# A vision tower kernel: new layout of the patch embedding, one load queue, batch 1's taps behind batch 0's projection

### What does this kernel compute?

```python
xp = pad(x, 8 rows at the end of T, mode='edge')           # x: (2, 64 channels, T=128, V=64)
patches = 16 windows of 16 rows, stride 8, for each v      # 1024 tokens per batch, order (v, window)
h = concat(real, imag of rfft(patches, 'ortho')) @ W.T     # 64 numbers per token
# mixer on layernorm(h): D_INNER 128, 64 states, conv of 4 taps over tokens
xc = silu(causal depthwise conv(x_int) + conv_b); delta = softplus(dl @ W_dt + b_dt)
y = selective_scan(xc, delta, A, B, C, D) * silu(res); h = h + y @ W_out
# feed-forward on layernorm(h): 2 layers, each token group of 32 picks 1 of 16 experts
h = h + ffn(layernorm(h), route_id, ...)
```

### What was edited?

Each batch of x is loaded as two halves of T, one on partitions 0 to 63 and one on 64 to 127, in whole row ranges and with eight rows more (from the other half, or the last row repeated, which GpSimd writes). SyncE's queue carries all loads up to the expert matrices, in the order of the list; GpSimd keeps a few small ones, issued after x of batch 0. A tap is now four matmuls of 64 by 64, one for each half of T and each half of V. The tokens stand as 128 partitions by 512 (two halves of the sequence over each other), so centering, variance and norm are one piece per batch, and the convolution has four taps of 64 rows each. Of batch 1, four taps stand behind batch 0's projection and twelve behind its two step matmuls; the experts follow them. Two constants' layouts, the token weights' 32 smaller matmuls, and the separate buffer of the tail (tl) go with it. Lines of the new and changed parts:

```diff
+XR = T // 2 + STRIDE
+XH = 40
...
+        def load_rows(queue, b):
+            halves = x[b].rearrange("c (h t) v -> h c t v", h=2)
+            queue.dma_start(xs[:, b, 0:XH, :], halves[:, :, 0:XH, :]).then_inc(ld[f"s_x{b}0"], 16)
+            queue.dma_start(xs[:, b, XH:T // 2, :], halves[:, :, XH:T // 2, :]).then_inc(ld[f"s_x{b}1"], 16)
+            queue.dma_start(xs[0:CH, b, T // 2:XR, :], x[b, :, T // 2:XR, :]).then_inc(ld[f"s_x{b}2"], 16)
         @block.sync
         def _(sp):
+            sp.dma_start(dftc[:, :], dft).then_inc(ld["s_dft"], 16)
+            for k in range(4):
+                load_token_weights(sp, k)
+            load_rows(sp, 0)
+            sp.dma_start(cst[:, :], const).then_inc(ld["s_const"], 16)
+            for h in range(2):
+                sp.dma_start(w_in2[64 * h:64 * h + 64, :], w_in).then_inc(ld["s_convw"], 16)
+            sp.dma_start(taps[:, :, :], conv_k.rearrange("(a k) d -> a k d", a=1).broadcast_to([128, KC, DI])
+                         ).then_inc(ld["s_convw"], 16)
+            sp.dma_start(cb[:, :], conv_b.rearrange("(p a) -> p a", a=1)).then_inc(ld["s_convw"], 16)
+            sp.dma_start(wx[:, :], w_x).then_inc(ld["s_attw"], 16)
+            sp.dma_start(wdt[:, :], w_dt).then_inc(ld["s_attw"], 16)
+            sp.dma_start(bdt[:, :], b_dt.rearrange("(p a) -> p a", a=1)).then_inc(ld["s_attw"], 16)
+            load_rows(sp, 1)
+            sp.dma_start(wsh[:, :, :], ws.rearrange("l s h d -> h (l s) d")).then_inc(ld["s_ws"], 16)
             for k in range(2):
-                load_token_weights(sp, k)
-            for b in range(B):
-                for k in range(2):
-                    for h in range(b + 1):
-                        sp.dma_start(xs[CH * h:CH * h + CH, b, 8 * k:8 * k + 8, :], x_v[b, h, :, 8 * k:8 * k + 8, :]
-                                     ).then_inc(ld[f"s_x{b}{k}"], 16)
-                for h in range(b + 1):
-                    sp.dma_start(xlast[CH * h:CH * h + CH, b, :], x[b, :, T - 1, :]).then_inc(ld[f"s_x{b}1"], 16)
-                if b == 0:
-                    sp.dma_start(wsh[:, :, :], ws.rearrange("l s h d -> h (l s) d")).then_inc(ld["s_ws"], 16)
-                    for k in range(2):
-                        sp.dma_start(wi2[:, k, :], wi).then_inc(ld["s_wio"], 16)
...
+            pool.wait_ge(ld["s_x01"], 16)
+            load("s_attv", alog[:, :], a_log)
+            load("s_attv", dpar[:, :], d_par.rearrange("(p a) -> p a", a=1))
+            load("s_attv", wout[:, 0, :], w_out)
             load("s_route", rid[:, :], route.rearrange("(a n) -> a n", a=1))
             load("s_route", ridb[:, :], route.rearrange("(a n) -> a n", a=1).broadcast_to([96, NG]))
...
             pool.memset(seg[:, :, 0:1], 0.0).then_inc(s_setx, 1)
             pool.memset(carry[:, :, :], 0.0).then_inc(s_setx, 1)
+            for b in range(B):
+                pool.wait_ge(ld[f"s_x{b}1"], 16)
+                if b == 0:
+                    pool.wait_ge(s_setx, 2)
+                else:
+                    pool.wait_ge(s_xedge, b)
+                pool.tensor_copy(xs[CH:128, b, T // 2:XR, :], bc(xs[CH:128, b, T // 2 - 1:T // 2, :], [CH, STRIDE, V])
+                                 ).then_inc(s_xedge, 1)
 
             steps = [1]
...
             act.preload_act_table_set("natural_log_exp_and_others")
             weights()
-            tokens(0, 0)
-            tokens(0, 1)
+            tokens(0)
             act.wait_ge(s_set, 1)
-            square(0, 0)
-            square(0, 1)
-            rstd(0, 0)
-            rstd(0, 1)
-            decay_rates()
-            tokens(1, 0)
-            act.wait_ge(ld["s_convw"], 80)
+            square(0)
+            rstd(0)
+            act.wait_ge(ld["s_convw"], 64)
             swish(0)
+            tokens(1)
             softplus(0, 1)
             softplus(0, 0)
-            tokens(1, 1)
+            decay_rates()
+            square(1)
+            rstd(1)
             decay(0)
             rdecay(0)
-            square(1, 0)
-            square(1, 1)
-            rstd(1, 0)
-            rstd(1, 1)
             tail_decay(0)
             general(0)
             swish(1)
...
+            def tokens(b, taps_at, parts):
                 if b == 0:
+                    pe.wait_ge(s_weff, 2)
+                for k in range(3 if max(parts) else 1):
+                    pe.wait_ge(ld[f"s_x{b}{k}"], 16)
+                n, first = NP // 4 * len(parts), NP // 4 * parts[0]
+                for t in taps_at:
+                    if t >= STRIDE and parts[-1] == 1:
+                        pe.wait_ge(s_xedge, b + 1)
+                    for h in range(2):
+                        rows = xs[CH * h:CH * h + CH, b, STRIDE * first + t:STRIDE * (first + n - 1) + t + 1:STRIDE, :]
+                        for w in range(2):
+                            last = mm(half(ps[b][0], h)[64 * w:64 * w + 64, V // 2 * first:V // 2 * (first + n)],
+                                      weff[CH * h:CH * h + CH, t, :], rows[:, :, V // 2 * w:V // 2 * w + V // 2],
+                                      start=t == 0 and first == 0, stop=t == PATCH - 1, skip_group_check=True)
+                if parts[-1] == 1 and taps_at[-1] == PATCH - 1:
+                    last.then_inc(s_tok, 1)
...
+            def centered(b):
+                pe.wait_ge(s_tokA, b + 1)
+                pe.wait_ge(s_tokB, b + 1)
+                if b == 0:
+                    pe.wait_ge(ld["s_const"], 16)
+                else:
+                    pe.wait_ge(s_exc, 8)
+                mm(half(ps[b][1], 0), c_cc, tok[b][:, :], start=True, stop=True).then_inc(s_cc, 1)
+            def variance(b):
+                pe.wait_ge(s_sq, b + 1)
+                mm(half(ps[b][0], 0), c_bd, half(slot(b, K0), 0), start=True, stop=True).then_inc(s_var, 1)
+            def conv(b):
                 pe.wait_ge(s_wconv, 1)
+                pe.wait_ge(s_xn, b + 1)
+                for k in reversed(range(KC)):
+                    if k == KC - 2:
+                        pe.wait_ge(s_halo, b + 1)
+                    for c in range(2):
+                        last = mm(half(ps[b][1], c), w_conv[64 * c:64 * c + 64, k, :],
+                                  xn[b][64 * c:64 * c + 64, k:k + HL], start=k == KC - 1, stop=k == 0)
+                last.then_inc(s_xc, 1)
...
                 l, e = k // 4, 4 * (k % 4)
                 pe.wait_ge(ld[f"s_wr{k // 2}"], 16)
                 pe.wait_ge(s_prep, 1)
+                pe.wait_ge(s_ftrc, 1)
...
             pe.wait_ge(s_warm, 1)
-            keep_warm(12, ps[1][0][:, 0:HL])
+            keep_warm(9, ps[1][0][:, 0:HL])
             token_weights()
-            keep_warm(5, ps[1][0][:, 0:HL])
-            tokens(0, 0)
-            tokens(0, 1)
-            tokens_last(0)
-            centered(0, 0)
-            centered(0, 1)
-            variance(0, 0)
-            variance(0, 1)
-            small_weights()
-            tokens(1, 0)
+            keep_warm(6, ps[1][0][:, 0:HL])
+            tokens(0, range(PATCH), [0])
+            tokens(0, range(PATCH), [1])
+            centered(0)
+            variance(0)
+            attn_weights()
             delta_weights()
-            conv(0, 0)
+            conv(0)
+            residual(0)
+            tokens(1, range(0, 4), [0, 1])
+            delta(0, 1)
+            delta(0, 0)
+            tokens(1, range(4, PATCH), [0, 1])
+            ffn_weights()
             experts(0)
             experts(1)
-            conv(0, 1)
             experts(2)
             experts(3)
-            residual(0)
             experts(4)
-            delta(0, 1)
             experts(5)
             experts(6)
-            delta(0, 0)
             experts(7)
-            tokens(1, 1)
-            tokens_last(1)
             first_state(0)
             safe_lanes(0)
+            centered(1)
+            variance(1)
             first_state_c(0)
-            centered(1, 0)
-            centered(1, 1)
-            variance(1, 0)
-            variance(1, 1)
             tail(0)
             general(0)
-            conv(1, 0)
-            conv(1, 1)
+            conv(1)
             residual(1)
...
+            def norm(b):
+                dve.wait_ge(s_rstd, b + 1)
+                v.tensor_tensor(xn[b][:, KC - 1:KC - 1 + HL], half(ps[b][1], 0), half(slot(b, K1), 0), ALU.mult
                                 ).then_inc(s_xn, 1)
+                dve.wait_ge(s_xn, b + 1)
+                v.tensor_copy(xn[b][64:128, 0:KC - 1], xn[b][0:64, HL:HL + KC - 1]).then_inc(s_halo, 1)
...
             constants()
             token_weights()
-            tokens(0, 0)
+            tokens(0)
             conv_weights()
-            tokens(0, 1)
-            tokens(0, 2)
-            small_weights()
-            norm(0, 0)
-            norm(0, 1)
+            attn_weights()
+            norm(0)
             delta_weights()
-            tokens(1, 0)
+            out_weights()
             routes()
+            tokens(1)
```

(169 more changed lines are left out.)

60 lines of the change are left out of this document (18 added, 42 removed).

### Where does the old version spend its time?

How to read it: one execution, slowest core, us unless ns; L and a number is a source line. 1 busy time by engine, 2 the same in 40 slices (tenths; PEclk the granted TensorE clock), 3 DMA queues, 4 the chain that set the end, 5 groups by cost and what they waited for, 6 DMA issues and landing times.

```text
span 130.2 us, 2018 instructions
## 1 busy us (share of the span) xinstructions
PE 111.0 (85%) x592; PEld 56.8 (44%) x592; DVE 72.6 (56%) x123; ACT 62.5 (48%) x97; POOL 41.3 (32%) x73
## 2 busy tenths in 40 slices
PE   6939099879999996899976299988699999999992
PEld 2234044424455642333231123345356496477791
DVE  1005002313695699998999995899997341004411
ACT  0302002248363973969799435999116940322310
POOL 6999206400000054467592045468000000000000
PEclk9996558999999999999999959999679975569995
DMA  3999999999980003140413314132200001000011
GB/s 59 165 178 235 271 202 185 205 194 168 290 195 5 0 0 103 61 151 13 164 58 104 121 40 166 38 123 82 79 5 0 0 27 59 0 5 0 5 40 40
DMA packets 16478, 12.48 MB, mean 96 GB/s; under 512 B 3092, under 2 KB 16292, under 8 KB 16468
## 3 DMA queue, kind: packets, MB, share of 16 engines
q1 hardware_dynamic: 13986, 10.39, 34.7%
q10 hardware_dynamic: 1730, 1.21, 4.5%
q0 software_dynamic: 752, 0.75, 3.5%
HBM read 7.63 MB, written 0.52 MB: 63 GB/s over the span
## 4 chain that ended last, share of the span: by engine, by line
PE 53%; DVE 19%; DMA 11%; ACT 9%; issue 5%; ACTq 1%; DVEq 0%
DMA xs<-in_x 11%; PE ps L537 10%; PE ps L703 6%; PE ps L680 6%; PE ps L569 3%; PE ps L654 3%; PE ps L644 3%; PE ps L604 2%; PE ps L648 2%; PE ps L575 2%; PE ps L642 2%; DVE xs L928 2%; PE ps L700 2%; DVE xs L945 2%; PE ps L675 2%
## 5 line engine op out<-in xcount | busy, mean ns | idle before, releaser
L309 POOL COPY wsel<-wexp x32 | 17.8, 595 | 11.8 <-issue 11.7
L537 PE MATMUL ps<-xs,weff 128*128 128x512 f32 x32 | 16.5, 672 | 3.1 <-DMA xs<-in_x 3.1
L537 PEld LDWEIGHTS ps<-xs,weff 128*128 128x128 f32 x32 | 6.7, 218 | 11.6 <-issue 11.6
L342 ACT ACTIVATE tok<-ps 64x512 f32<-64x512 f32 x4 | 4.1, 1028 | 15.6 <-PE ps L537 15.6
L296 POOL TENSOR_TENSOR wrn<-wx,u 128x1024 f32<-128x1024 f32 x2 | 4.2, 2108 | 21.7 <-DVE wexp L873 21.7
L1017 DVE COPY xs<-ps 128x512 f32<-128x512 f32 x6 | 4.1, 690 | 12.3 <-PE ps L689 12.1
L439 ACT ACTIVATE xs<-ps 128x512 f32<-128x512 f32 x8 | 4.8, 596 | 12.7 <-PE ps L680 12.7
L867 DVE COPY tok<-ps 64x448 f32<-64x448 f32 (+2 forms) x6 | 4.1, 737 | 11.3 <-PE ps L537 11.2
L680 PE MATMUL ps<-wsel,xs 128*32 128x128 f32 x256 | 10.0, 305 | 0.0
L720 PE MATMUL ps<-warm 128*128 128x512 bf16 x17 | 7.6, 632 | 1.2 <-DVE warm L816 1.2
L703 PE MATMUL ps<-woT,xs 128*128 128x64 f32 x32 | 8.4, 419 | 0.0
(11 more groups left out here) (154 smaller groups left out, 217.3 us busy)
## 6 DMA issues: line engine op xcount, KB each, us to landing
wsel<-wexp SPq DMA_DIRECT2D x32, 128.0 KB, 2.0
xs<-in_x SPq DMA_DIRECT2D x6, 512.0 KB, 14.8
wrn<-in_L_ffn_Wr SPq DMA_DIRECT2D x4, 512.0 KB, 11.5
xs<-in_x ACTq DMA_DIRECT2D x2, 512.0 KB, 15.0
out_tokens<-xs SPq DMA_DIRECT2D x4, 128.0 KB, 1.7
cst<-shape_constants POOLq DMA_DIRECT2D x1, 257.0 KB, 7.3
early<-in_L_tok_W SPq DMA_DIRECT2D x2, 72.0 KB
early<-in_L_tok_W ACTq DMA_DIRECT2D x2, 72.0 KB
```

Of the source, the lines that this page charges most:

```text
L309: pool.tensor_copy(wsel[:, bass.ds(i * 4 + k, 1), :, :], wexp[:, bass.ds(picked[k], 1), :, :]).then_inc(s_sel0, 1)
L537: last = mm(half(ps[b][0], k), weff[:, q, :, :], xs[:, b, 8 * k:8 * k + 8, V * q:V * q + V], start=q == 0, stop=q == 3)
```

### How long did it take before?

| | before |
|---|---|
| median of 3 runs | 130.71 us (130.13 to 132.59) |
| span of the profiled execution | 130.2 us |
| TensorE busy | 111.0 us (85%) |
| VectorE busy | 72.6 us (56%) |
| ScalarE busy | 62.5 us (48%) |
| GpSimd busy | 41.3 us (32%) |
| load of x, share of the chain that ended last | 11% |
| matmuls of the taps (line 537) | 16.5 us busy |

### What was expected?

The stretch up to batch 0's first state was taken to decide: 42.5 + 4 + 3 + 6 + 4 + 1.3 + 0.7 + 2.8 + 0.7 = 65 us, 4 late, plus 1 to 3 for TensorE's clock; predicted 136.0 us, range 131.0 to 140.5.

### What happened to the run time?

The edit cost 53.1% of the run time.

The changed kernel takes 200.06 us (median of 4 runs, 198.67 to 201.23) against 130.65 us before (now the median of four runs): ratio 1.531, 95% interval 1.519 to 1.543. It is 69.4 us slower. The comparisons leave out executions that ran over 1.5% above their kernel's fastest, so a ratio can differ a little from that of two medians.

The account below looks back on a forecast made before the run.

Parts of the forecast that it names:

- In one queue with long rows I estimate 10 us for the first windows, 12 for all.: Load of batch 0's x at the kernel's start: estimated 10 us for its first windows, 12 for all, against 14.29 before.
- A shift there should reach the end: Start to batch 0's first state, 60.96 us before: work behind it is almost unchanged, so a shift there moves the end.
- The step sums of the order: Steps up to batch 0's first state, summed in their new order: softplus starts near 42.5 us, first state near 65, 4 late.
- VectorE builds the experts behind that, no longer in softplus's shade: After batch 0's softplus and last step sum: VectorE's expert work is no longer hidden, 5.2 us, 6 with the weights.
- The way to the other side: Kernel's start: x lands near 8 us, clock stays full, everything 6 us earlier, 128.5 us; faster by over 2% had chance 0.08.

### Why was the prediction wrong?

The main cause of the 69.4 us is the shape in which x is loaded. The change reads both halves of T with one load, whose source has the 2 halves outermost, and such a load ran on 2 of 16 transfer engines: between 5 and 25 us the share of busy transfer engines was 0.12 (2/16 is 0.125) at 52 GB/s, with two packets under way at nearly every moment, where the kernel before had 165 to 271 GB/s. With each of these loads issued as two, one for each half, and nothing else altered, the share was 0.99 at 220 GB/s and the kernel took 145.51 us instead of 200.06. The converse was shown too, in one run: with batch 0's x in the kernel before read by loads led by 2, with rows of 1 KB, these ran at 47 GB/s, and it took 168.63 us.

The Trainium skill, "DMA: Bandwidth & Descriptors", section "Why a DMA increments its semaphore by 16 and not by 1", says that a load is spread over the largest number of engines up to 16 that divides the slowest dimension of both sides; for 2 against 128 that is 2. By that rule, the trace agrees: 0.12 of 16. The same page of the Trainium skill, section "Rules for kernel authors", advises one transfer of 128 partitions rather than two to disjoint halves. Here the measurement decides the other way, since that one transfer was led by 2: two loads gave 145.51 us and one 200.06.

**The step that failed: "In one queue with long rows I estimate 10 us for the first windows, 12 for all."** This is the time that the load of x takes in the sum. No row of the trace stood behind it. The estimate looked at the length of the rows and at the number of queues and took all 16 transfer engines for granted. The first windows landed at 31.1 us, the two large pieces of batch 0 at 46.5 and those of batch 1 at 90.4; the prediction hadn't considered when batch 1's x lands at all. With the halves loaded apart the figures were 12.4 us for the first windows, 16.0 for the two large pieces and about 20 for the third load, the eight extra rows. Counted from the first issue at 2.90 us, as the prediction counts the load of before, that is 9.5, 13.1 and about 17, so the first windows were estimated well and "all" was 5 us short.

**"A shift there should reach the end": right.** The prediction put the whole effect ahead of batch 0's first state, at 60.96 us before. It began at 128.98, 68.0 us later, and the kernel lost 69.4. With the halves apart it began at 75.67, 14.7 later, and the kernel lost 14.8.

**The step sums of the order: right in kind, too small.** The kernel with the halves apart is the one that the prediction had in mind, and its 145.51 us lie outside the predicted 131 to 140.5 too. The prediction's sum put the first state at 65 us; it began 10.7 us later. Where:

- The last taps were to end at 22.5 us, held back by GpSimd's copy of the edge rows. They ended at 26.6. The copy did start late, at 23.91, but with it moved ahead of GpSimd's loads the taps ended only 1.8 us earlier, and the kernel's time doesn't show it (145.17 us against 145.51): the taps of the second half of the windows also wait, by exclusion, for the third load of x, in at 19.7. So the copy was one of two gates, and the other opened late too.
- The convolution took 5.40 us and not 3.4: the granted clock was 0.69 from 32.3 to 37.8 us, after 6 us in which TensorE had had only 3 us of work. In the changed kernel the same matmuls took 3.70 us at full clock. The prediction named this for 1 to 3 us, but kept only 1 in the predicted time. So softplus began at 48.1 us, not at 42.5.
- The experts took 8.4 us from the step sums' end (55.7 us) to their own (64.05), not 6: the clock was 0.54 at their start, behind 8 us (48 to 56) in which TensorE had 0.6 us of work and then waited for VectorE.
- Two matmuls for the first state stand between the experts and batch 1's centering, which began at 65.07 us, 1.0 after the experts. They were missing from the sum.
- Softplus with the step sums (7.6 us for 7), copy, centering and norm of batch 0 (5.8 for 6), batch 1's norm (4.3 for 4), decay, product, scans and norm (5.7 for 5.5) came nearly as predicted.

**"VectorE builds the experts behind that, no longer in softplus's shade": right, as part of the second cause.** The second cause is the new order of the work behind batch 0's projection. With softplus, experts and batch 1's taps put back close to the order of the kernel before, on top of the halves loaded apart and GpSimd's copy moved forward, the kernel took 132.86 us: of the 14.8 us that were left, that gives back 12.7, and the copy by itself gave nothing that can be measured. With the order alone put back it took 137.55 us, at a spread of 133.43 to 138.49 that goes with TensorE's granted clock (0.892 for the fastest, 0.859 for the slowest), so that the order's own share lies between 8 and 12 us. The order was put back as a whole, so how much of it is the experts' place and how much softplus behind batch 1's taps is not shown.

**The way to the other side, x in near 8 us and 128.5 us in all, did not come about.** The direction, slower, was forecast with a chance of 0.75, but for reasons that make up a fifth of the loss (14.8 of 69.4 us); the rest is no merit of the forecast.

### What carries over to other kernels?

Before counting bytes and row lengths of a load, look at the outermost dimension of both its sides: it can take 16 engines down to 2, and the profile's share of busy transfer engines shows it, because it sits at a small fraction (0.12) while everything waits for the load. Gathering two loads into one is no saving if the rearranged source then begins with a dimension of 2. And when filler work of an engine is moved from under another engine's wait to behind it, price it in full, with the lower TensorE clock that follows the wait.

### What did the runs show of the hardware that was not expected?

- A load led by a dimension of 2 moves 47 to 52 GB/s, with rows of 1 KB (47) as with rows of 10 KB (52), and the queue that issued it stays occupied: SyncE needed 21.32 us to issue the third load of batch 0, which with the halves apart took 0.60, and 2.70 us for each load of 128 KB when the kernel before was given such loads. In the kernel before SyncE is held as well (10.71 us for four loads of 512 KB), but there the transfers move 165 to 271 GB/s.
- With all engines, rows of 10 KB did not go faster than rows of 1 KB: 220 GB/s from 5 to 16 us with the halves apart, 212 in the same stretch of the kernel before, both mixed with smaller loads.
- Eight times the engines moved 4.2 times the bytes (220 GB/s against 52): a packet of 10 KB took 385 ns with two engines at work and 795 ns (median) with sixteen. What limits the sixteen is not shown.
- Matmuls of 64 by 64 on the four quarters of TensorE overlap: 64 records of 128 columns took 1.98 us at full clock, 31 ns each. In the kernel before, 8 records of 512 columns on the whole array took 3.44 us at full clock, which is 107 ns for 128 columns. In the changed kernel, behind a wait of 10 us, the granted clock was 0.50 and the same 64 records took 3.69 us.
